# Shared-expert stage of a two-layer block with mixtures of experts: four batches written out without a barrier between them

**Profile.** How to read it: one execution, slowest core, us unless ns; L and a number is a source line. 1 busy time by engine, 2 the same in 40 slices (tenths; PEclk the granted TensorE clock), 3 DMA queues, 4 the chain that set the end, 5 groups by cost and what they waited for, 6 DMA issues and landing times.

```text
span 2584.8 us, 39973 instructions
## 1 busy us (share of the span) xinstructions
PE 2287.3 (88%) x10461; PEld 1364.4 (53%) x10482; DVE 1772.1 (69%) x4588; ACT 1280.0 (50%) x1705; POOL 1391.5 (54%) x762
## 2 busy tenths in 40 slices
PE   4858577589999999999999999999999977659995
PEld 3536445345555555655655555556556543326664
DVE  5666575667777777778778777777787745544444
ACT  0312222146666666666666666666666631114442
POOL 1111111137776767767767767768667663532221
PEclk7879787879999999999999999999999987869998
DMA  6020202100000000000000000000000011011114
GB/s 245 1 90 0 89 1 88 27 7 15 13 10 14 20 10 14 10 12 14 18 12 12 12 12 11 13 21 10 14 13 9 14 74 56 29 30 42 43 42 122
DMA packets 70262, 83.32 MB, mean 32 GB/s; under 512 B 18276, under 2 KB 55524, under 8 KB 70056
## 3 DMA queue, kind: packets, MB, share of 16 engines
q1 hardware_dynamic: 65864, 73.81, 9.1%
q0 software_dynamic: 4352, 8.99, 1.1%
HBM read 52.19 MB, written 32.66 MB: 33 GB/s over the span
## 4 chain that ended last, share of the span: by engine, by line
PE 81%; DVE 7%; issue 4%; POOL 3%; ACT 2%; DMA 2%; SPq 1%; POOLq 0%; DVEq 0%; ACTq 0%
PE P L1662 18%; PE P L1626 11%; PE P L1647 9%; PE P L1648 9%; PE P L1613 4%; PE P L1835 2%; PE P L1839 2%; PE P L1858 2%; PE P L1669 2%; POOL slots L613 2%; PE P L1680 2%; PE P L1595 2%; PE P L1548 2%; PE P L1467 2%; PE P L1562 2%
## 5 line engine op out<-in xcount | busy, mean ns | idle before, releaser
L1314 ACT ACTIVATE big<-P 128x1024 f32<-128x1024 f32 x512 | 511.9, 1021 | 188.3 <-PE P L1648 84.4
L950 DVE CUSTOM_DVE_ANT_0 big<-P,near 128x512 f32<-128x512 f32 x512 | 348.5, 681 | 231.2 <-PE P L1626 230.9
L1662 PE MATMUL P<-big,V 128*64 128x512 f32 x2048 | 481.3, 602 | 0.0
L575 POOL TENSOR_TENSOR opair<-opair,big 128x1024 f32<-128x1024 f32 x192 | 457.0, 2380 | 13.3
L575 POOL TENSOR_TENSOR spair<-spair,big 128x1024 f32<-128x1024 f32 x192 | 456.9, 2380 | 13.2
L1626 PE MATMUL P<-Ka,Qa 96*128 96x512 f32 x1024 | 452.1, 463 | 4.8 <-DVE mhalf L950 3.3
L1647 PE MATMUL P<-Qa,Ka 97*128 97x512 f32 x1024 | 407.6, 398 | 0.5 <-ACT big L1314 0.5
L953 DVE TENSOR_REDUCE mhalf<-P 128x1 f32<-128x512 f32 x512 | 349.1, 682 | 85.6 <-PE P L1626 75.7
L1648 PE MATMUL P<-Qb,Kb 128*128 128x512 f32 x1024 | 406.3, 397 | 0.0
L1626 PEld LDWEIGHTS P<-Ka,Qa 96*128 96x128 f32 x1024 | 185.9, 191 | 224.2 <-issue 118.6
L562 POOL TENSOR_TENSOR big<-big,sinv 128x512 f32<-128x512 f32 x64 | 81.7, 1277 | 378.0 <-DVE sinv L925 378.0
(11 more groups left out here) (273 smaller groups left out, 3532.2 us busy)
## 6 DMA issues: line engine op xcount, KB each, us to landing
slots<-later SPq DMA_DIRECT2D x4, 4224.0 KB, 15.4
Ka<-auxrows SPq DMA_DIRECT2D x66, 128.0 KB, 2.2
big<-in_wex SPq DMA_DIRECT2D x8, 768.0 KB, 9.1
xt<-slots SPq DMA_DIRECT2D x76, 66.0 KB, 1.8
wqk<-in_whead SPq DMA_DIRECT2D x66, 64.0 KB, 1.8
near<-in_aux SPq DMA_DIRECT2D x66, 64.0 KB, 1.8
big<-yrows SPq DMA_DIRECT2D x8, 512.0 KB, 7.2
modb<-modrows SPq DMA_DIRECT2D x4, 768.0 KB, 5.1
```

Of the source, the lines that this page charges most:

```text
L575: pool.tensor_tensor(psum8[s][:, :], psum8[s][:, :], pfull[:, j % RING, :], ALU.add).then_inc(S["p_added"], 1)
L950: dve.tensor_tensor_reduce(scratch, P[:, 6 + i, :], near[s][:, left:left + HALF], -1.0, 3.0e38, ALU.add, ALU.min, mhalf[:, i, t:t + 1]).th ...
L1314: act.activation(pfull[:, j, :], banks(2 * (j % 2)), ACT.Exp, scale=DH1 ** -0.5).then_inc(S["exp_done"], 1)
L1662: mm = pe.matmul(P[64 * i:64 * i + 64, 4, :], V1[:, j, s, :], half(pfull[:, j, :], i), start=(j == 0), stop=(j == T - 1))
```

**Timings so far.**

| what | us |
|---|---|
| median of 3 runs | 2587.2 |
| lowest, highest | 2586.89, 2588.2 |
| the profiled execution, its own time | 2586.66 |
| its span in the trace | 2584.8 |
| TensorE busy | 2287.3 (88%) |
| VectorE busy | 1772.1 (69%) |
| ScalarE busy | 1280.0 (50%) |
| GpSimd busy | 1391.5 (54%) |

**Reference program.**

```python
h = _layernorm(x, axis=-1) * (1 + cb) + sb
x = x + gb * _L1_ffn_ref(h, ...)

# _L1_ffn_ref: 8 experts, top 2, hidden width 512
probs = jax.nn.softmax(flat @ gate_W.T, axis=-1)
top_v, top_i = jax.lax.top_k(probs, K)
gates = jnp.zeros((T, e), probs.dtype).at[jnp.arange(T)[:, None], top_i].set(top_v)
g = jax.nn.silu(jnp.einsum('td,edf->etf', flat, w1_e))
u = jnp.einsum('td,edf->etf', flat, w3_e)
out_e = jnp.einsum('etf,efd->etd', g * u, w2_e)
routed = jnp.einsum('te,etd->td', gates, out_e)
gs = jax.nn.silu(jnp.einsum('bsd,ndf->nbsf', hidden_states, w1_s))
us = jnp.einsum('bsd,ndf->nbsf', hidden_states, w3_s)
shared = jnp.einsum('nbsf,nfd->bsd', gs * us, w2_s) / w1_s.shape[0]
return alpha * shared + (1.0 - alpha) * routed
```

**Patch.** The loop over four batches in this stage is written out in full on every engine, with one meeting at its end in place of one for each batch. Semaphores count on through the batches. There are two buffers `hps` for the rows and two lists `slots_i`, and the turned input alternates between `hT` and `hTc`. VectorE takes the moments of batch b + 1 after units 3 and 4 of batch b, its norm after unit 5, and its half of the turned input after unit 6; TensorE turns batch b + 1 in after unit 6 and the down product of unit 5. GpSimd takes the inverse root of batch b + 1 after the first tile's scatter of batch b and the rows of batch b + 1 after the last. The output of the shared expert is scaled by ScalarE (VectorE before), turned behind unit 0 of the next batch into bank 0 (bank 2 before) and added there. The map of tiles is computed once, after unit 5 of the last batch. The modulation vectors are read from `modT` without a copy.

```diff
-        hp = sb("hp", [128, T, ROW])
+        hps = [sb(f"hp{s}", [128, T, ROW]) for s in range(2)]
...
-        slot_i = sb("slot_i", [128, K1N, T], I32)
+        slots_i = [sb(f"slot_i{s}", [128, K1N, T], I32) for s in range(2)]
...
+        hTs = [hT[:, :], hTc]
...
@@ SyncE @@
-            with sp.Fori(0, B) as b:
-                meet(sp.snap(b * 4 + 4 * (B + 3)))
+            meet(4 * (B + 3))
             sp.wait_ge(G["we_in"], 16 * E1)
-            sp.wait_ge(G["scattered"], 16 * K1N * T * B)
...
@@ GpSimd @@
-            with pool.Fori(0, B) as b:
-                inverse_root("d0")
-                pool.wait_ge(S["ln_norm"], T)
-                payload = hp[:, :, 2:2 + D]
-                pool.tensor_tensor(payload, xn[:, :, :], over(modd[:, b, 1, :], [128, T, D]), ALU.mult).then_inc(S["h_rows"], 1)
-                pool.wait_ge(S["h_rows"], 1)
-                pool.tensor_tensor(payload, payload, over(modd[:, b, 0, :], [128, T, D]), ALU.add).then_inc(S["h_rows"], 1)
-                def scatter(t, c):
-                    pool.indirect_dma_start(slots, bass.IndirectOffsetOnAxis(slot_i[:, c, t:t + 1], 0), hp[:, t, 2 * c:2 * c + D + 2], None,
-                                            element_offset=2 * c).then_inc(G["scattered"], 16)
-                pool.wait_ge(S["h_rows"], 2)
-                pool.wait_ge(S["slots"], 1)
-                pool.wait_ge(S["gates"], 2)
-                pool.wait_ge(S["dests"], 2)
-                for t in range(T):
-                    scatter(t, 0)
-                    scatter(t, 1)
-                pool.wait_ge(G["scattered"], pool.snap(b * (16 * K1N * T) + 16 * K1N * T))
-                pool.sem_inc(G["passed"], 1)
-                end_batch(pool, b + B + 1)
+            def scattered(b):
+                pool.wait_ge(G[f"scattered{b % 2}"], 16 * K1N * T * (b // 2 + 1))
+            def payload(b):
+                rows = hps[b % 2][:, :, 2:2 + D]
+                pool.wait_ge(S["ln_norm"], (b + 1) * T)
+                if b >= 2:
+                    scattered(b - 2)
+                pool.tensor_tensor(rows, xn[:, :, :], over(modd[:, b, 1, :], [128, T, D]), ALU.mult).then_inc(S["h_rows"], 1)
+                pool.wait_ge(S["h_rows"], 2 * b + 1)
+                pool.tensor_tensor(rows, rows, over(modd[:, b, 0, :], [128, T, D]), ALU.add).then_inc(S["h_rows"], 1)
+                pool.wait_ge(S["h_rows"], 2 * b + 2)
+            def scatter(b, t):
+                for c in range(K1N):
+                    pool.indirect_dma_start(slots, bass.IndirectOffsetOnAxis(slots_i[b % 2][:, c, t:t + 1], 0), hps[b % 2][:, t, 2 * c:2 * c + D + 2], None,
+                                            element_offset=2 * c).then_inc(G[f"scattered{b % 2}"], 16)
+            inverse_root("d0")
+            payload(0)
+            for b in range(B):
+                pool.wait_ge(S["slots"], b + 1)
+                pool.wait_ge(S["gates"], 2 * b + 2)
+                pool.wait_ge(S["dests"], 2 * b + 2)
+                scatter(b, 0)
+                if b + 1 < B:
+                    inverse_root(f"d{b + 1}")
+                for t in range(1, T):
+                    scatter(b, t)
+                if b + 1 < B:
+                    payload(b + 1)
+            scattered(B - 2)
+            scattered(B - 1)
+            end_batch(pool, B + 1)
...
@@ VectorE: the steps are functions of b now; only what differs in them is shown @@
-            with dve.Fori(0, B) as b:
-                x = tok(xs[:, b, :])
-                dve.tensor_copy(modv[:, :], modT[:, :, b]).then_inc(S["vec_copied"], 1)
-                dve.wait_ge(S["vec_copied"], 1)
-                for i in range(NHALF):
-                    half_moments("d0", i, x)
-                for i in range(NHALF):
-                    half_norm("d0", i, x, xn)
-                hT_half("d0", 6, modv[:, MODS + 4:MODS + 5], modv[:, MODS + 3:MODS + 4])
...
+            def route_slots(b):
...
+                if b >= 2:
+                    dve.wait_ge(G[f"scattered{b % 2}"], 16 * K1N * T * (b // 2))
+                hp = hps[b % 2]
+                dve.tensor_copy(slots_i[b % 2][:, :, :], slot[:, :, :]).then_inc(S["slots"], 1)
...
-                route_logits()
-                route_probs()
-                unit(0)
-                route_hits()
-                unit(1)
-                unit(2)
-                route_slots()
-                for u in range(3, UNITS):
-                    unit(u)
-                dve.wait_ge(S["downd_mm"], UNITS)
-                dve.tensor_scalar(hT[:, :], banks(0), modv[:, MODS + 5:MODS + 6], None, ALU.mult).then_inc(S["ydT_copied"], 1)
-                tile_map()
-                dve.wait_ge(S["yd_turned"], 1)
-                dve.tensor_tensor(x[:, :, :], tiles(2), x[:, :, :], ALU.add).then_inc(S["xd_done"], 1)
-                end_batch(dve, b + B + 1)
+            def turned_in(b):
+                dve.wait_ge(S["turned"], NHALF * b + 1)
+                dve.tensor_scalar(half(hTs[b % 2], 0), P[:, 6, :], modT[:, MODS + 4, b:b + 1], modT[:, MODS + 3, b:b + 1], ALU.mult, ALU.add).then_inc(S["hT_dve"], 1)
+
+            def moments_of(b, i):
+                half_moments(f"d{b}", i, tok(xs[:, b, :]))
+
+            def norms_of(b):
+                if b > 0:
+                    dve.wait_ge(S["h_rows"], 2 * b - 1)
+                for i in range(NHALF):
+                    half_norm(f"d{b}", i, tok(xs[:, b, :]), xn)
+
+            def add_out_of(b):
                 x = tok(xs[:, b, :])
+                dve.wait_ge(S["yd_turned"], b + 1)
+                dve.tensor_tensor(x[:, :, :], tiles(0), x[:, :, :], ALU.add).then_inc(S["xd_done"], 1)
+
+            for i in range(NHALF):
+                moments_of(0, i)
+            norms_of(0)
+            turned_in(0)
+            for b in range(B):
+                ahead = b + 1 < B
+                route_logits(b)
+                route_probs(b)
+                unit(b, 0)
+                if b > 0:
+                    add_out_of(b - 1)
+                route_hits(b)
+                unit(b, 1)
+                unit(b, 2)
+                route_slots(b)
+                unit(b, 3)
+                if ahead:
+                    moments_of(b + 1, 0)
+                unit(b, 4)
+                if ahead:
+                    moments_of(b + 1, 1)
+                unit(b, 5)
+                if ahead:
+                    norms_of(b + 1)
+                else:
+                    tile_map()
+                unit(b, 6)
+                if ahead:
+                    turned_in(b + 1)
+                unit(b, 7)
+            add_out_of(B - 1)
+            end_batch(dve, B + 1)
...
@@ ScalarE @@
-            with act.Fori(0, B) as b:
-                hT_half("d0", 6, modv[:, MODS + 4:MODS + 5], modv[:, MODS + 3:MODS + 4])
-                act.wait_ge(S["rd_sub"], 1)
+            def turned_in(b):
+                act.wait_ge(S["turned"], NHALF * b + 2)
+                act.activation(half(hTs[b % 2], 1), P[:, 7, :], ACT.Identity, bias=modT[:, MODS + 3, b:b + 1], scale=modT[:, MODS + 4, b:b + 1]).then_inc(S["hT_act"], 1)
+            turned_in(0)
+            for b in range(B):
+                act.wait_ge(S["rd_sub"], b + 1)
                 act.activation(rexp[:, :, 0:E1], rlog[:, :, 0:E1], ACT.Exp).then_inc(S["rd_exp"], 1)
                 for u in range(UNITS):
-                    act.wait_ge(S["w1_mm"], u + 1)
-                    if u >= 2:
-                        act.wait_ge(S["gu_done"], u - 1)
+                    n = b * UNITS + u
+                    if u == UNITS - 1 and b + 1 < B:
+                        turned_in(b + 1)
+                    act.wait_ge(S["w1_mm"], n + 1)
+                    if n >= 2:
+                        act.wait_ge(S["gu_done"], n - 1)
                     act.activation(half(silu, u % 2), P[:, 2 + u % 2, :], ACT.Silu).then_inc(S["silu_done"], 1)
-                end_batch(act, b + B + 1)
+                act.wait_ge(S["downd_mm"], (b + 1) * UNITS)
+                act.activation(hTs[b % 2], banks(0), ACT.Copy, scale=modT[:, MODS + 5, b:b + 1]).then_inc(S["ydT_copied"], 1)
+            end_batch(act, B + 1)
...
@@ TensorE: turn_in, route_in and rank hold the matmuls of turn, route and rank of before @@
+            def unit(b, u):
+                n, c, i = b * UNITS + u, u // NHALF * 128, u % 2
+                if n >= 2:
+                    pe.wait_ge(S["silu_done"], n - 1)
+                pe.matmul(P[:, 2 + i, :], wsh[:, c:c + 128], half(hTs[b % 2], i), start=True, stop=True).then_inc(S["w1_mm"], 1)
+                if n >= 2:
+                    pe.wait_ge(S["gu_done"], n - 1)
+                pe.matmul(P[:, 4 + i, :], wsh[:, F1 + c:F1 + c + 128], half(hTs[b % 2], i), start=True, stop=True).then_inc(S["w3_mm"], 1)
+            def down(b, u):
+                c, i = u // NHALF, u % 2
+                pe.wait_ge(S["gu_done"], b * UNITS + u + 1)
+                if u == 0 and b > 0:
+                    pe.wait_ge(S["xd_done"], b)
```

(191 more changed lines are left out.)

103 lines of the change are left out of this document (3 added, 100 removed).

**Forecast.** Two nearly equal chains, GpSimd's 28.5 us and the router and units' 29.5 us, were taken to set a 30 us period in place of 49.0; 3 x 19 = 57 us less gives 2530 us, range 2521 to 2542.

**After the run.** The edit saved 2.2% of the run time.

| | us |
|---|---|
| before, median of 4 runs | 2587.55 (2586.89 to 2588.20) |
| changed, median of 4 runs | 2530.76 (2528.47 to 2535.58) |
| ratio, with its 95% interval | 0.9783, 0.9766 to 0.9800 |
| profiled execution of the changed kernel: time, span | 2535.58, 2532.6 |

The account below looks back on a forecast made before the run.

Parts of the forecast that it names:

- The gain is three old periods less three new ones; three times 19 is 57 us: Four-batch stage: lead, last 16 scatters and final meeting stay; three periods fall from 49.0 to 30 us, 57 us less.
- GpSimd's own chain (scatters, inverse roots, passes over the rows) takes 28.5 us a period: GpSimd per batch: scatters 20.5 us, two inverse roots 2.5, two row passes 4.5, semaphore waits about 1; 28.5 us.
- the allowance of 1 us for semaphores: Small semaphore waits on GpSimd, put at about 1 us of its 28.5 us per batch.
- The chain of the router and the shared expert's 8 units takes 29.5 us: Router and units per batch: 27.9 us, plus turns 2.5 and residual add 1.2, less faster router matmuls; about 29.5 us.
- the stretch from the first router matmul to the first scatter: First part of the router and units chain, taken as 16.6 us from the old profile.
- The rest of the chain, 11.3 us plus the turn in: From first scatter to the end of the last down product, 11.3 us; turns in and out together some 2.5 us.
- The two chains hold each other up a little, so 30 us a period: GpSimd's 28.5 us and the units' 29.5 us, nearly equal, delay each other slightly; new period 30 us.
- The final meeting stays as it was: Meeting at the stage's end: the change leaves it alone, so it adds nothing to gain or loss.
- The tile map delays units 6 and 7 of the last batch but not the end: Last batch: the tile map delays units 6 and 7 by its own length, but they end before the last scatters.
- The strongest way to lose, code fetched late and function tables reloaded in every batch: Written-out streams fetch code, ScalarE reloads tables, batches stretch past 49 us; some 2592 us, held unlikely (slower: 0.01).

**Why the time fell as forecast, and where the forecast's sum was wrong.**

The time fell by 56.8 us, ratio 0.9783 (0.9766 to 0.9800), because a batch of this stage no longer waits for the one before it to end: from a batch's first scatter to the next one's pass 29.1 us, where 49.0 passed. Over the three periods that makes 59.7 us. The main cause is that norm, turn, router and rank of the next batch run under the scatters of the present one. With only that undone, and still no meeting between batches, the periods were 41.4 us and the kernel took 2569.1 us beside 2531.4 for the changed one on the same chip: 37 of the 59.7 us. The other 22.6 us came without it. 17.0 of them are the time from a batch's last scatter to the next one's first inverse root (landing, drain, meeting and moments), 6.6 us a batch before and 1.0 without the meeting; 5.7 were not followed.

Point by point:

- *The gain is three old periods less three new ones; three times 19 is 57 us.* Right in kind. The three periods gave 59.7 us.
- *GpSimd's own chain (scatters, inverse roots, passes over the rows) takes 28.5 us a period.* Its own work is less. With the rows of the next batch made among the scatters, so that nothing held GpSimd up, the periods were 26.7 to 27.2 us. The scatters with their gaps take 19.8 us and not 20.5 (the batch used had a slow one in it, 1.30 us apiece where most take 1.26), and the allowance of 1 us for semaphores was not needed.
- *The chain of the router and the shared expert's 8 units takes 29.5 us.* This step failed. With the passes over the rows left out for two batches, that chain by itself took 26.0 us from one router to the next, and TensorE waited 0.59 us of them. What was too long is the stretch from the first router matmul to the first scatter. The forecast took 16.6 us for it from a batch in which the granted clock was 0.74 of full in that stretch, and corrected it too little: at the full clock, with turn out and residual add inside, it is 14.0 us. The router's 16 matmuls, for one, take 1.85 us there and took 3.55 at a granted clock of 0.50. The rest of the chain, 11.3 us plus the turn in, measured 12.0.
- *The two chains hold each other up a little, so 30 us a period.* Right in kind and too small in size: it was given 0.5 us. Measured were 29.1 us, where the longer of the two chains is 26.8: GpSimd waits 2.28 us in each period, and TensorE 1.9 us in the first and 2.8 in the others, both for VectorE. GpSimd's two passes over the rows (2.37 and 2.01 us) fall just on VectorE's ranking: its product of two operands took 2.99 us where it takes 0.21, its cast to whole numbers 1.60 where it takes 0.17, and the scatters and TensorE's next down product wait for what follows. With the passes moved ahead of that point the wait was gone and the kernel took 6.3 us less.
- *The final meeting stays as it was.* This failed too. GpSimd's drain in it grew from 1.36 to 5.31 us, 3.95 us given back. It now follows 64 indirect transfers, not 16; with a drain in every batch the last one took 1.35 us.
- *Not in the forecast:* at one turn of the loop over the expert tiles, whose code did not change, VectorE stands still for 5.4 to 5.9 us in every written-out version. The first 2.8 to 3.1 us of it follow the branch at that turn, and the kernel before has them too (2.78 us). New is a second pause of 2.2 to 2.5 us behind it, for which the trace shows no wait. From the first to the last product of that loop pass 232 to 237 us in those versions and 230 before; the net loss is 2 to 5 us, and 6 in the slowest profile.
- *The tile map delays units 6 and 7 of the last batch but not the end.* Right: the last residual add ends at 2250.1 us and the last scatter is issued at 2250.48.
- *The strongest way to lose, code fetched late and function tables reloaded in every batch.* Tables are loaded twice a batch, 1.28 us each, and so they were before. They are in the 26.0 us. The periods came out the same to 0.1 us, so the written-out stage itself shows no stall.

The forecast of 2530 lay within 1 us of the measured 2530.8 partly by luck, because errors cancelled. Within the period the longer chain was put 2.7 us too long (29.5 for 26.8) and the mutual delay 1.8 us too short. Outside it, 3 us too little from the three periods and a first scatter that came 3 to 5 us earlier in the two profiles of the changed kernel stood against 4 us in the final drain and some 3 us in the tile loop that the forecast did not count. Over half of those 3 to 5 us arose ahead of the stage, and why was not followed.

The passes and VectorE's small operations take turns, by what the runs show. In the changed kernel a product with both operands in SBUF and a cast ended with GpSimd's pass, and two reductions between them took their usual 0.22 us. With single buffers, where the cast came first, the next two products were held up instead (2.39 and 2.04 us). The Trainium skill has this rule under "SBUF: two separate sides" and "Who interferes with whom" of its page "SBUF — State Buffer": VectorE with two SBUF inputs, against a GpSimd operation that reads SBUF, or in a 2-port mode, takes turns with GpSimd for whole instructions, while a `tensor_reduce` does not; by that rule, the traces agree. In which mode the cast ran, no trace shows.

Open: what VectorE waits for in the two pauses at the turn of the loop was not tested. The trace shows packets of 8 KB on an instruction queue in that stretch, before and after the change. The Trainium skill, "Runtime: NRT & Kernel Launch", section "Instruction fetch mechanics", says that a taken branch to code outside the pages at hand holds an engine until they are fetched, which would fit the first pause; the second has no branch before it. No run here separates it from other causes.

**What to carry to other kernels.**

When a loop over batches is opened, write down each engine's own work per batch and the chain through all engines separately, and take durations for the chain from a stretch where TensorE's clock is already full: here the stretch with the router, taken at 0.74 of the clock, made the chain some 3 us too long. Then look at what the engines will do at the same moment that they did not before; two GpSimd passes of 2 us placed on VectorE's small SBUF operations cost 2 us a batch, and moving one call gave 6 us. Account for what the barriers did besides waiting: here four drains of 1.36 us, one at each meeting, became one of 5.31 us at the end. With a drain in each batch, placed where GpSimd idled, the last was 1.35 us again and the periods did not grow.

**What the runs showed of the hardware.**

- A drain on GpSimd takes longer with more indirect transfers issued since the last one, though all have landed, but not in proportion: 1.13 to 1.27 us after none (2.23 at the kernel's start), 1.34 to 1.39 us after 16 and 5.31 us after 64, in eight traces.
- VectorE's operations of 0.2 us wait whole GpSimd passes of 2.0 and 2.4 us out when they have two SBUF inputs or cast within SBUF; reductions beside the same passes take 0.22 us.
- TensorE was granted the full 2.4 GHz through the written-out stage, where it was busy for 25.7 of 29 us, and 0.74 in the mean where it waited some 15 us at a time between batches, with 0.50 (1.2 GHz) just after such a wait.
- At one turn of the tile loop VectorE paused 2.8 to 3.1 us after its branch in all eight traces; the written-out versions have a second pause of 2.2 to 2.5 us behind it, in a loop that was not touched.
